# Token statistics of two tiles in one interleaved instruction, and two small instructions after them in place of seven

## The edit

One statistics instruction reads two neighbouring tiles in turns (element 0 of the first, element 0 of the second, element 1 of the first, and so on), so that its even half is one tile and its odd half the other. Mean and sum of squares of each tile then stand in the result, and joining falls away: two small instructions make the negated mean and the variance (three for the input norm). The wait for the previous shift moves in front of the statistics.

```diff
@@ -74,9 +74,7 @@
 
 
         NORMS = 2 + NBATCH
-        st = sb("st", [P, NORMS, NT, 6])
-        sdiff = sb("sdiff", [P, NORMS, NT])
-        sdev = sb("sdev", [P, NORMS, NT])
+        st = sb("st", [P, NORMS, NT // 2, 6])
         negmean = sb("negmean", [P, NORMS, NT])
         veps = sb("veps", [P, NORMS, NT])
         rstd = sb("rstd", [P, NORMS, NT])
@@ -253,6 +251,20 @@
 
         def natural(a):
             return a.rearrange("p (t j x) -> p t j x", j=NQ, x=Q)
+
+
+
+        def two_in_turn(a):
+            return a.rearrange("p (t d) -> p d t", t=2)
+
+        def by_tile_of_pair(norm):
+            return st[:, norm, :, :].rearrange("p a (k f) -> p (a k) f", f=3)
+
+        def tile_means(norm):
+            return by_tile_of_pair(norm)[:, :, 1]
+
+        def tile_squares(norm):
+            return by_tile_of_pair(norm)[:, :, 2]
 
         block = ctx.enter_context(nc.Block())
 
@@ -1289,28 +1301,18 @@
 
         @block.vector
         def _(dve):
-            def tile_statistics(norm, name, src, tiles=range(NT)):
-
-                for t in tiles:
-                    last = nc.vector.bn_stats(st[:, norm, t, :], src(t))
-                last.then_inc(sig(name + "_st"), 1)
-
-            def token_statistics(norm, name, st_count, count):
+            def pair_statistics(norm, src, b, pairs):
+
+                for k in pairs:
+                    last = nc.vector.bn_stats(st[:, norm, k, :], two_in_turn(xb(src, b, 2 * k * P, 2 * P)))
+                return last
+
+            def token_statistics(norm, name, st_count):
 
                 dve.wait_ge(sig(name + "_st"), st_count)
-
-                nc.vector.tensor_tensor(negmean[:, norm, :], st[:, norm, :, 1], st[:, norm, :, 4], ALU.add)
-                nc.vector.tensor_tensor(sdiff[:, norm, :], st[:, norm, :, 1], st[:, norm, :, 4], ALU.subtract)
-                nc.vector.tensor_tensor(sdev[:, norm, :], st[:, norm, :, 2], st[:, norm, :, 5], ALU.add) \
-                    .then_inc(sig(name + "_sum"), 1)
-                dve.wait_ge(sig(name + "_sum"), count)
-                nc.vector.tensor_tensor(sdiff[:, norm, :], sdiff[:, norm, :], sdiff[:, norm, :], ALU.mult)
-                nc.vector.tensor_scalar(negmean[:, norm, :], negmean[:, norm, :], -0.5, None, ALU.mult)
-                nc.vector.tensor_scalar(sdev[:, norm, :], sdev[:, norm, :], 1.0 / D, EPS, ALU.mult, ALU.add) \
-                    .then_inc(sig(name + "_sq"), 1)
-                dve.wait_ge(sig(name + "_sq"), count)
-                nc.vector.scalar_tensor_tensor(veps[:, norm, :], sdiff[:, norm, :], 0.25, sdev[:, norm, :],
-                                               ALU.mult, ALU.add).then_inc(sig(name + "_var"), 1)
+                nc.vector.tensor_scalar(negmean[:, norm, :], tile_means(norm), -1.0, None, ALU.mult)
+                nc.vector.tensor_scalar(veps[:, norm, :], tile_squares(norm), 1.0 / D, EPS, ALU.mult, ALU.add) \
+                    .then_inc(sig(name + "_var"), 1)
 
             def input_statistics(b):
 
@@ -1319,25 +1321,13 @@
                 else:
                     dve.wait_ge(sig(f"x_loaded_{b}"), 16)
                 k = 2 + b
-                for t in range(NT):
-                    last = nc.vector.bn_stats(st[:, k, t, :], xb(xraw, b, t * P, P))
-                last.then_inc(sig("in_st"), 1)
+                pair_statistics(k, xraw, b, range(NT // 2)).then_inc(sig("in_st"), 1)
                 dve.wait_ge(sig("in_st"), b + 1)
-                nc.vector.tensor_tensor(negmean[:, k, :], st[:, k, :, 1], st[:, k, :, 4], ALU.add)
-                nc.vector.tensor_tensor(sdiff[:, k, :], st[:, k, :, 1], st[:, k, :, 4], ALU.subtract)
-                nc.vector.tensor_tensor(sdev[:, k, :], st[:, k, :, 2], st[:, k, :, 5], ALU.add) \
-                    .then_inc(sig("in_sum"), 1)
-                dve.wait_ge(sig("in_sum"), b + 1)
-                nc.vector.tensor_tensor(sdiff[:, k, :], sdiff[:, k, :], sdiff[:, k, :], ALU.mult)
-                nc.vector.tensor_scalar(negmean[:, k, :], negmean[:, k, :], -0.5, None, ALU.mult)
-                nc.vector.tensor_scalar(sdev[:, k, :], sdev[:, k, :], 1.0 / D, None, ALU.mult) \
-                    .then_inc(sig("in_sq"), 1)
-                dve.wait_ge(sig("in_sq"), b + 1)
-                nc.vector.scalar_tensor_tensor(sdev[:, k, :], sdiff[:, k, :], 0.25, sdev[:, k, :],
-                                               ALU.mult, ALU.add).then_inc(sig("in_dev"), 1)
-                dve.wait_ge(sig("in_dev"), b + 1)
-                nc.vector.tensor_scalar(both_var[:, b, :], sdev[:, k, :], 1.0 + EPS, EPS * EPS, ALU.mult, ALU.add)
-                nc.vector.tensor_scalar(veps[:, k, :], sdev[:, k, :], EPS, None, ALU.add).then_inc(sig("in_var"), 1)
+                nc.vector.tensor_scalar(both_var[:, b, :], tile_squares(k), (1.0 + EPS) / D, EPS * EPS,
+                                        ALU.mult, ALU.add)
+                nc.vector.tensor_scalar(negmean[:, k, :], tile_means(k), -1.0, None, ALU.mult)
+                nc.vector.tensor_scalar(veps[:, k, :], tile_squares(k), 1.0 / D, EPS, ALU.mult, ALU.add) \
+                    .then_inc(sig("in_var"), 1)
 
             def first_norm1_half(b):
 
@@ -1493,10 +1483,6 @@
                 nc.vector.tensor_tensor(ys[:, :, :], psS[:, :].rearrange("p (k d) -> p k d", d=D), wb[:, :, D:2 * D],
                                         ALU.add).then_inc(sig("ys_ready"), 1)
 
-            def norm1_half(batch, half):
-
-                tile_statistics(0, "ln1", lambda t: xb(X, batch, t * P, P), range(4 * half, 4 * half + 4))
-
             def stage_w1(l):
 
                 wait(dve, "h_done", NF * 4 * l)
@@ -1567,22 +1553,22 @@
 
                 if there(n):
                     dve.wait_ge(sig("x1_added"), n + 1)
-                    tile_statistics(1, "ln2", lambda t: xb(X, n % NBATCH, t * P, P))
                     wait(dve, "ln2_shift", n)
-                    token_statistics(1, "ln2", n + 1, n + 1)
+                    pair_statistics(1, X, n % NBATCH, range(NT // 2)).then_inc(sig("ln2_st"), 1)
+                    token_statistics(1, "ln2", n + 1)
 
             def statistics1(n, half):
 
                 if there(n) and n >= NBATCH:
                     wait(dve, "y_added", 2 * (n - NBATCH) + half + 1)
-                    norm1_half(n % NBATCH, half)
+                    wait(dve, "ln1_shift", turned_before1(n))
+                    pair_statistics(0, X, n % NBATCH, range(2 * half, 2 * half + 2)).then_inc(sig("ln1_st"), 1)
 
             def variances1(n):
 
                 if there(n) and n >= NBATCH:
                     k = turned_before1(n)
-                    wait(dve, "ln1_shift", k)
-                    token_statistics(0, "ln1", 2 * k + 2, k + 1)
+                    token_statistics(0, "ln1", 2 * k + 2)
 
             def blocks_of_norm1(n):
```

## What the kernel has to compute

```python
def _layernorm(x, w, b):
    m = jnp.mean(x, axis=-1, keepdims=True)
    v = jnp.mean(jnp.square(x - m), axis=-1, keepdims=True)
    return (x - m) * jax.lax.rsqrt(v + LN_EPS) * w + b
...
xn = _layernorm(x, axis=-1)               # input norm, without w and b
...
for i in range(DEPTH):                    # 6 layers
    xn = _layernorm(x, ln1_w[i], ln1_b[i])
    q, k, v = xn @ wq[i], xn @ wk[i], xn @ wv[i]       # split into 8 heads
    ...                                                # linear attention
    x = attn @ wo[i] + bo[i] + x
    xn = _layernorm(x, ln2_w[i], ln2_b[i])
    hdn = xn @ w1[i]
    hdn = jnp.where(hdn >= 0, hdn, LEAKY_SLOPE * hdn)
    x = hdn @ w2[i] + x
...
g = _silu(_L0_ffn_ref(xn, ...))           # top-1 of 8 experts on the input norm
return x_in + s * g
```

## The kernel as it stood

| What | Value |
| --- | --- |
| time, median of 3 | 596.95 us |
| span of the profiled execution | 594.9 us |
| TensorE busy | 578.7 us (97%) |
| VectorE busy | 540.1 us (91%) |
| ScalarE busy | 434.8 us (73%) |
| GpSimd busy | 311.1 us (52%) |
| chain that ended last: PE, DVE, DMA | 75%, 11%, 4% |

### Its profile

One profiled execution on the slowest core, in us unless ns is written; L12 is line 12 of the kernel. 1 busy time (PEld: TensorE's weight loads), 2 busy tenths in 40 slices (PEclk: granted clock), 3 DMA queues, 4 the chain that ended last, 5 costly groups with the idle time before them and its releaser, 6 DMA issues.

```text
span 594.9 us, 12614 instructions
## 1 busy us (share of the span) xinstructions
PE 578.7 (97%) x4166; PEld 516.3 (87%) x4166; DVE 540.1 (91%) x1352; ACT 434.8 (73%) x763; POOL 311.1 (52%) x308
## 2 busy tenths in 40 slices
PE   7999999999999999999999999999999999999897
PEld 7899897887978889889889898898898898898796
DVE  6887999999988999999999999999999999988865
ACT  2658595876976868868768768768779678687652
POOL 5896134755852772442442532433523766867752
PEclk9989999999999999999999999999999999999999
DMA  8209233323224154445435435445342351441102
GB/s 282 75 10 328 72 110 121 124 94 130 95 84 152 71 152 146 112 133 169 124 123 163 109 141 150 116 163 158 103 165 80 108 167 57 129 156 62 45 36 106
DMA packets 74946, 73.20 MB, mean 123 GB/s; under 512 B 27265, under 2 KB 65153, under 8 KB 74882
## 3 DMA queue, kind: packets, MB, share of 16 engines
q1 hardware_dynamic: 72400, 68.18, 35.6%
q0 software_dynamic: 2048, 4.20, 2.3%
q10 hardware_dynamic: 434, 0.02, 0.0%
HBM read 39.87 MB, written 32.51 MB: 122 GB/s over the span
## 4 chain that ended last, share of the span: by engine, by line
PE 75%; DVE 11%; DMA 4%; issue 3%; POOL 3%; ACT 2%; SPq 1%; DVEq 0%; ACTq 0%; POOLq 0%
PE psY L513 23%; PE psH L406 6%; PE psS L558 6%; PE psH L407 6%; PE psH L408 6%; PE psT L592 6%; PE psT L401 6%; PE psT L526 5%; PE psM L538 5%; DVE st L1295 2%; PE psS L455 2%; DMA through<-blocks 1%; DVE X L1563 1%; DVE hid L1553 1%; DMA turned<-through 1%
## 5 line engine op out<-in xcount | busy, mean ns | idle before, releaser
L513 PE MATMUL psY<-w_all,hid 128*128 128x128 f32 x1536 | 188.7, 276 | 2.5 <-DVE hid L1553 1.8
L513 PEld LDWEIGHTS psY<-w_all,hid 128*128 128x128 f32 x1536 | 182.0, 193 | 6.6 <-issue 2.3
L1553 DVE TENSOR_TENSOR hid<-psH,hsl 128x512 f32<-128x512 f32 x192 | 127.2, 676 | 13.6 <-ACT hsl L936 13.1
L936 ACT ACTIVATE hsl<-psH 128x512 f32<-128x512 f32 x192 | 108.3, 591 | 42.0 <-PE psH L408 38.5
L2038 POOL TENSOR_TENSOR rstd<-veps,minus_half 128x8 f32<-128x8 f32 x44 | 72.7, 1653 | 61.2 <-DVE veps L1312 61.0
L2134 POOL TENSOR_TENSOR qsm<-qe,qrec 128x1024 f32<-128x1024 f32 x24 | 46.5, 1938 | 97.8 <-DVE qrec L1636 97.8
L2112 POOL TENSOR_TENSOR xn_lo<-xn,xn_hi 128x512 fp32r<-128x512 f32 x48 | 60.6, 1282 | 69.4 <-ACT xn_hi L1000 69.4
L406 PE MATMUL psH<-xn_hi,w_hi 128*128 128x512 f32 x192 | 86.4, 450 | 3.7 <-DVE hid L1553 3.4
L966 ACT ACTIVATE xh<-X,shift,rstd 128x128 f32<-128x128 f32 x188 | 77.0, 482 | 8.9 <-POOL shift L2041 8.7
L408 PE MATMUL psH<-xn_lo,w_hi 128*128 128x512 f32 x192 | 76.1, 396 | 0.0
L407 PE MATMUL psH<-xn_hi,w_lo 128*128 128x512 f32 x192 | 76.0, 396 | 0.0
(11 more groups left out here) (161 smaller groups left out, 1024.9 us busy)
## 6 DMA issues: line engine op xcount, KB each, us to landing
through<-turn SPq DMA_DIRECT2D x22, 512.0 KB, 2.7
turn<-through SPq DMA_DIRECT2D x88, 128.0 KB
through<-blocks SPq DMA_DIRECT2D x20, 512.0 KB, 3.2
turned<-through SPq DMA_DIRECT2D x80, 128.0 KB, 2.8
wb<-expert_rows SPq DMA_DIRECT2D x40, 128.0 KB, 2.0
sorted_x<-blocks SPq DMA_DIRECT2D x5, 512.0 KB, 4.4
xs_xsT<-sorted_x SPq DMA_DIRECT2D x40, 64.0 KB, 2.5
sorted_y<-ys SPq DMA_DIRECT2D x10, 256.0 KB, 2.4
```

The source lines that it names most:

```text
L513: last = nc.tensor.matmul(tile(psY, t), tile(hid[:, c, :], t), w2_all[:, n // NBATCH, c, :], start=(c == 0 and t == 0), stop=(c == NC - 1) ...
L936: nc.scalar.activation(hsl[:, i % 2, :], psH[:, i % 2, :], ACT.Copy, scale=SLOPE) \
L1553: nc.vector.tensor_tensor(hid[:, i % NC, :], psH[:, i % 2, :], hsl[:, i % 2, :], ALU.max) \
```

## Timing with the edit

The edit saved 0.69% of the run time.

The kernel takes 593.17 us (median of six, 589.80 to 595.50) where the kernel before takes 597.10 us in the same job: a ratio of 0.9931, 95% interval 0.9906 to 0.9956. The profiled execution took 592.61 us, with a span of 590.9 us.

A forecast was written before the change was run, and what follows sets the result against it. TensorE was taken to bound the kernel, with time back only at its gaps: 2 us each at the opening, middle and end, 6 us in sum, giving 591.0 us, 8 times in 10 between 586.5 and 595.5 us.

The forecast's parts named there:

- term for the opening: First 30 us, TensorE gap 3.5 us: the path runs through VectorE and GpSimd, so the first norms give perhaps 2 us.
- TensorE bounds the kernel: Between 225 and 300 us TensorE is busy 75.00 of 75.00 us; shorter VectorE work there only makes slack.
- 0.9 us less of VectorE in a norm: Each of 44 norms saves nearly 0.9 us, 40 us of VectorE, but most lies under a full TensorE.
- 0.3 us of each norm from shorter statistics: Statistics of a norm's four pairs: a pair holds VectorE about 0.35 us for 0.42 now, 0.3 us less.
- 2 us in the middle: Between 75 and 150 us TensorE loses 2.4 us; about 2 us come back over two such stretches.
- 2 of 3.5 us at the end: Last item's statistics: the 1.80 us instruction disappears; its stall might reappear elsewhere, so 2 us of about 3.5 are counted.
- the stall of the small addition: At the end, in the last item's statistics, one small addition took 1.80 us, and products after it 0.43 us.
- The way to the other side: Strided statistics take twice the estimate, some 0.7 us; a norm gets 0.5 us longer, opening and end lose 2 us: 599 us.

## Review

### Why the prediction was right, and which of its terms were off

The prediction was 591.0 us, 6 us under the kernel before, and faster was given 0.83; measured were 593.17 us, 3.9 us less (ratio 0.9931, interval 0.9906 to 0.9956), and 4.4 us less when the change was run once more (0.9919, 0.9888 to 0.9950). Direction and range held; the sum was half too large, above all by its term for the opening (2 us forecast, 0.4 measured).

**The main cause.** Five small VectorE instructions fewer in each norm are the gain, not the shorter statistics. With two small instructions in place of seven and the statistics as they were (it leaves out joining the halves, so its mean and variance are those of the even elements), the kernel took 590.34 us for 596.61 (ratio 0.9897); with the two-tile statistics and seven small instructions it took 597.94 for 595.84 (1.0027, 1.0002 to 1.0052). Most of the gain lies in two places, and it arises in two ways.

*The last norm, about 2 us: an instruction that is held.* In the kernel before, the third of the seven small instructions lasted 1.87 us where its like takes 0.16, until 0.03 us behind the end (562.63 us) of a GpSimd product of 1.92 us: it was held by that product. The leaky maximum behind it came late and TensorE stood for 1.76 us. With two instructions there is no third to be caught. The changed form in this norm alone was worth 2.0 us (0.9967, 0.9944 to 0.9989), and moving only that GpSimd product out of the way 2.2 us (0.9967, 0.9943 to 0.9990).

*Between 56 and 230 us (from the first chunk of hidden products of item 0 to the fifth of item 7), 1.5 to 2.4 us: a shorter row of instructions.* Here TensorE waits for leaky maxima that stand behind the small instructions in VectorE's list. TensorE's waits between 95 and 232 us (us in total, times, longest), in the kernel before:

```profile
PE psY L513 <- DVE hid L1553: 1.8, 2, 0.9
PE psH L406 <- DVE hid L1553: 1.7, 2, 1.2
```

and in the kernel after:

```profile
PE psY L525 <- DVE hid L1539: 0.9, 1, 0.9
PE psH L418 <- DVE hid L1539: 0.7, 1, 0.7
```

3.5 us of such waits become 1.6. Holds aren't what is saved here: the first small instruction of a norm was held in 18 of 44 norms before and in 18 after, and of those behind it only the one in the last norm was held. What is saved is the row behind the first one. From its end to the end of the variance VectorE needed 0.72 us before and 0.07 us after (medians of the 44 norms). One case before, from the timeline of VectorE and TensorE:

```profile
199.24 1.55 DVE L1302 TENSOR_TENSOR negmean<-st 128x8 f32<-128x8 f32 x1
...
201.34 0.17 DVE L1312 SCALAR_TENSOR_TENSOR veps<-sdiff,sdev 128x8 f32<-128x8 f32 x1
201.43 0.69 DVE L1553 TENSOR_TENSOR hid<-psH,hsl 128x512 f32<-128x512 f32 x1
...
202.17 1.05 PE L513 MATMUL psY<-w_all,hid 128*128 128x128 f32 x7 [0.94 <-DVE hid L1553]
```

and after:

```profile
197.84 1.03 DVE L1313 TENSOR_SCALAR negmean<-st 128x8 f32<-128x8 f32 x1
198.79 0.16 DVE L1314 TENSOR_SCALAR veps<-st 128x8 f32<-128x8 f32 x1
198.86 0.68 DVE L1539 TENSOR_TENSOR hid<-psH,hsl 128x512 f32<-128x512 f32 x1
```

The first is held in both (until 200.79 and 198.87 us). Before, the leaky maximum starts 0.64 us behind its end, and TensorE waits for 0.94 us; after, it starts at once, and that wait is gone. Every traced kernel with two small instructions in these norms got through that stretch in 171.5 to 172.4 us, those with seven in 173.85 or more.

The two profiled executions, before and after, are some 4 us apart: 0.4 up to 56 us, 1.9 in this stretch, 1.4 lost from there to the last norm, and 3.2 gained at it. Of these 3.2 us, 1.9 are the hold (5.9 us with it and 4.0 without it between the same two products, the clock full in both). The rest belongs to a fall of TensorE's clock behind the hold (granted 0.50 between 566 and 568 us) that the execution of the kernel before had, and two others with the same hold had not.

Point by point:

- *TensorE bounds the kernel, and where it is full nothing comes back.* Right. From 230 to 560 us the change gained nothing; its two traces were 1.4 and 1.8 us longer there. That isn't shown to be its doing: the kernel with only the last norm changed, which runs the instructions of the kernel before in that stretch, was 1.1 us longer too, and the change with the old buffer sizes only 0.4.
- *0.9 us less of VectorE in a norm, 40 us in all.* Somewhat too large: VectorE's busy time fell by 30.9 us. (Its groups by line fell by 9.3 us in statistics and 33.6 in small instructions, but they overlap.) The statistics estimate was good: 0.365 us for a pair where 0.35 was forecast.
- *0.3 us of each norm from shorter statistics, counted like the rest.* This step failed: with them alone there was no gain. In 18 of the 44 norms the first small instruction was held until GpSimd's current product ended, and there statistics that end earlier only make it wait longer: its mean over all norms rose from 411 to 513 ns, 0.1 * 44 = 4.5 us of the 9.3 that the statistics save. The prediction had no such hold for the first one. What the rest is worth on TensorE's path is not more than the runs scatter.
- *2 us at the opening, where TensorE had a gap of 3.5 us in 30.* Mis-sized; the first chunk of hidden products of item 0 ran only 0.41 us sooner, at 55 us. Of the 3.5 us, 2.02 lie ahead of TensorE's first instruction, in a wait for GpSimd that the change doesn't touch; the gap became 30.00 - 27.91 = 2.1 us. VectorE was ahead as forecast: the first normalised tiles were ready at 10.08 us instead of 11.60. But TensorE goes through 64 warm-up transposes first, and these took 10.16 us instead of 8.56, since the clock rose later in that execution. This is read from their pace, one each 0.21 us at first and one each 0.11 us later (20 products fell between 4 and 8 us, where the kernel before had 34); the clock column has 1.00 there in both. The first rows of TensorE's timeline before:

```profile
2.02 8.56 PE L462 MATMUL psM<-ident 128*128 128x128 f32 x64 [2.02 <-POOL ident L1993]
...
11.74 1.06 PE L401 MATMUL psH<-ident,xh 128*128 128x128 f32 x8 [1.04 <-DVE xh L1347]
```

and after:

```profile
2.02 10.16 PE L474 MATMUL psM<-ident 128*128 128x128 f32 x64 [2.02 <-POOL ident L1979]
...
12.16 1.07 PE L413 MATMUL psH<-ident,xh 128*128 128x128 f32 x8
```

  The wait of 1.04 us for VectorE is gone and the first products start 0.42 us later. The moment of the rise belongs to the execution and not to the kernel: when the change was run once more, its transposes took 8.95 us. This agrees with the Trainium skill ("TensorE: Matmul & The Clock Gate", Part 1), which says that the number of products at the low clock varies from run to run of one kernel. Over nine traces, with the estimated 1.7 us of a fall of the clock taken off where there was one, four kernels with changed input norms reached that product after 53.2 to 53.7 us and five without after 54.1 to 54.9, so the opening is worth some 0.9 us on the mean.
- *2 us in the middle, from less VectorE work ahead of TensorE's gaps.* Right: 1.9 us, by the small instructions alone (0.65 us a norm, where some 0.6 had been forecast for them).
- *2 of 3.5 us at the end, since the stall might come back elsewhere.* Right in size, in part by luck: the stall of the small addition didn't come back, so the reason for counting only 2 us was not the one that held. The slow products behind the stall (0.43 us instead of 0.23) are no part of its price: two other kernels with the same hold, and TensorE idle for 1.76 and 1.73 us behind it, kept the full clock.
- *The way to the other side, a strided statistics instruction of 0.7 us.* It didn't happen; it took 0.418 us, and held VectorE 0.365.

The hold agrees with the Trainium skill ("SBUF — State Buffer", Who interferes with whom): a VectorE instruction with two inputs in SBUF, or one in a two-port mode, shares a port pair with GpSimd, and whichever comes second waits out the other's whole instruction. Here the ends of the 18 held first instructions lay 26 to 39 ns behind the ends of GpSimd's products, for the two-input additions before and for the `tensor_scalar` that took their place. That it is GpSimd's product and not something else was tried in the last norm alone, by moving the product. Whether those `tensor_scalar` ran in a two-port mode no row shows.

**What stays open.** By the medians the parts don't add up. The change with the old seven instructions put back in the last norm alone took 590.58 us (0.9898, 0.9874 to 0.9922), 6.0 us under the kernel before, although its trace shows the hold and 1.76 us of idle TensorE; two small instructions alone gave 6.3 us; the change as it is only 3.9 and 4.4 us. Two things on record narrow this.

The first is TensorE's clock. The traces of those two kernels have no fall of it up to the last norm, the traces of the change one each (some 1.7 us of work). Five of the six timed executions of the change had a mean granted clock of 0.997 or less, and the sixth, at 0.999, took 589.80 us. When it was run once more, five of seven had 0.999 or more, with a median of 590.80 us, 4.1 us under the ten executions of the kernel before at 0.998 or more (594.94).

The second is the sizes of the buffers. Those two kernels keep the old ones; the change makes them smaller and so moves every later buffer. The change with the old sizes took 590.46 us beside 591.46 (0.9901 and 0.9919), which differ by less than the intervals; but at like clock it was faster each time, by over 0.8 us: 588.79 and 589.19 us at 0.999, where the change as it is took 590.06 and 590.32. If that holds, the changed instructions are worth the 6 us that were forecast, the hold in the last norm costs its 1.9 us (588.79 and 589.19 us without it, a median of 590.48 with it at 0.998 or more, old sizes in both), and the new sizes give some 2 us back. The executions are too few to show it, and how an address would cost time is open.

### What to carry to other kernels

Don't count small VectorE instructions that run beside GpSimd by their 0.17 us. A row of them keeps all that stands behind it in VectorE's list waiting, here for 0.72 us, and any of them may be held for the rest of a GpSimd instruction. Here the first of a row was held in 18 of 44 norms and one behind it only once, but that one stood ahead of what TensorE waited for and cost 1.9 us. When a short instruction has a long mean, compare the ends of its long cases with the ends of GpSimd's instructions; if they coincide, fewer instructions or another place for GpSimd's work gives the time back, and making what comes before the held one faster doesn't. Landmarks on the bounding engine (the starts of a few fixed instructions), taken from several traces, tell a gain that recurs from one that belongs to an execution. And before a difference of 0.3% is put down to an edit, compare executions of like granted clock.

### What the runs showed of the hardware that was not expected

- An 8-column VectorE instruction can take 1.87 us: it is held until GpSimd's product ends. The one ahead of it in the same list had still slipped in, at 560.71 us, where that product's recorded time begins. In that trace it was the only one held of the 264 that stand behind the first small instruction of a norm.
- TensorE's clock fell in one execution and stayed up in another where TensorE does the same work. In the traces of the kernel before and of the change it was granted 0.50 (1.2 of 2.4 GHz) between 36 and 38 us; with only the GpSimd product of the last norm moved, 500 us later, it stayed at 1.00. In all three TensorE ran the same logits products of eight columns shortly before, from 32.98, 32.57 and 33.13 us. Granted clock is the third number from the right; first the change, from 30 to 40 us:

```profile
30.00:40.00 10.00, 10.00 (x71) 9.52 (x70) 9.64 (x17) 5.30 (x8) 9.59 (x16) 0.83 0.01 2
```

  and with the product moved:

```profile
30.00:40.00 10.00, 10.00 (x79) 8.84 (x77) 9.76 (x22) 6.32 (x9) 9.70 (x15) 1.00 0.01 2
```

  TensorE counts as busy for all 10 us in both, so the loss shows only in the clock and in the count of products.
